# Column one-hots by single rows, routing read from PSUM, and W2 in products of 512 columns

## The diff under test

The copies of the logits from PSUM to SBUF are gone; the top two are found on PSUM itself. The two gate products go from VectorE to GpSimd, ahead of the labels. The columns' one-hots are made one row at a time with two scalars per partition (the place and the token). The high half of gelu meets both parts of W2 in one product of 512 columns, and y is put together from the two halves of the bank by two VectorE operations.

```diff
@@ VectorE, routing
-                lg = lgz[:, ts, NH:NH + NE]
+                v.wait_ge(lgt_done, h + 1)
+                lg = ps_lg[h][:, :].rearrange("p (t n) -> p t n", n=NP)[:, :, NH:NH + NE]
...
-            v.wait_ge(lgA_done, 1)
+            v.wait_ge(ch_in, 16)
+            nc.vector.tensor_copy(tok32[:, :], ch[:, C_TOK:C_TOK + 4 * NT:2]).then_inc(tok_done, 1)
             top_two(0)
-            v.wait_ge(lgt_done, 2)
-            nc.vector.tensor_copy(lgz[:, NT // 2:NT, :].rearrange("p t n -> p (t n)"), ps_lg[1][:, :]).then_inc(lgB_done, 1)
-            v.wait_ge(lgB_done, 1)
             top_two(1)
...
-            step(nc.vector.reciprocal(c[3], c[2]))
-            step(nc.vector.tensor_tensor(t8[:, :, :], both_te, prob[:, :, :], ALU.mult))
-            nc.vector.tensor_tensor(t8[:, :, :], t8[:, :, :], wide(c[3]), ALU.mult).then_inc(gates_done, 1)
+            nc.vector.reciprocal(c[3], c[2]).then_inc(psum_done, 1)
@@ GpSimd
+            pool.wait_ge(mask_done, 1)
+            pool.wait_ge(route_exp, 1)
+            step(nc.gpsimd.tensor_tensor(t8[:, :, :], both[:, :, :].rearrange("p e t -> p t e"), prob[:, :, :],
+                                         ALU.mult))
+            pool.wait_ge(psum_done, 1)
+            nc.gpsimd.tensor_tensor(t8[:, :, :], t8[:, :, :], c32[:, 3, :].unsqueeze(2).to_broadcast([P, NT, NE]),
+                                    ALU.mult).then_inc(gates_done, 1)
             labels()
@@ ScalarE
-                if g == 7:
-                    a.wait_ge(lgt_done, 1)
-                    nc.scalar.activation(lgz[:, 0:NT // 2, :].rearrange("p t n -> p (t n)"), ps_lg[0][:, :],
-                                         ACT.Copy).then_inc(lgA_done, 1)
@@ VectorE, one_hots(u)
-                nc.vector.tensor_tensor(pairs(oha[:, u % 2]), labelled(flat(colL[:, :, :]), NCOL), per_row(colA[:, k], NCOL),
-                                        ALU.is_equal).then_inc(cols_done, 1)
-                v.wait_ge(cols_done, u + 1)
-                nc.vector.tensor_tensor(pairs(ohv[:, u % 2]), pairs(oha[:, u % 2]), per_row(tok[:, k], NCOL),
-                                        ALU.mult).then_inc(ohv_done, 1)
+                for i in range(KB):
+                    q = KB * u + i
+                    ins = nc.vector.tensor_scalar(ohv[:, u % 2, i], flat(colL[:, :, :]), colA[:, q:q + 1], tok32[:, q:q + 1],
+                                                  ALU.is_equal, ALU.mult)
+                ins.then_inc(ohv_done, 1)
@@ TensorE, W2
-                        nc.tensor.matmul(ps_y[m], hi, w2s[:, half[m], c, D:2 * D], start=(c == 0), stop=False)
-                        nc.tensor.matmul(ps_y[m], hi, w2s[:, half[m], c, 0:D], start=False, stop=False)
-                        ins = nc.tensor.matmul(ps_y[m], lo, w2s[:, half[m], c, 0:D], start=False, stop=(c == KH - 1))
+                        nc.tensor.matmul(psz[:, m, :], hi, w2s[:, half[m], c, :], start=(c == 0), stop=False,
+                                         skip_group_check=True)
+                        ins = nc.tensor.matmul(psz[:, m, 0:D], lo, w2s[:, half[m], c, 0:D], start=False,
+                                               stop=(c == KH - 1), skip_group_check=True)
@@ VectorE, y
-                    nc.vector.tensor_scalar(y[:, m, :], ps_y[m], gate[:, n % 3, m:m + 1], None,
-                                            ALU.mult).then_inc(y_done, 1)
+                    nc.vector.tensor_scalar(y[:, m, :], psz[:, m, D:2 * D], gate[:, n % 3, m:m + 1], None,
+                                            ALU.mult).then_inc(ylo_done, 1)
+                    v.wait_ge(ylo_done, 2 * n + m + 1)
+                    nc.vector.scalar_tensor_tensor(y[:, m, :], psz[:, m, 0:D], gate[:, n % 3, m:m + 1], y[:, m, :],
+                                                   ALU.mult, ALU.add).then_inc(y_done, 1)
```

More of the change, by code:

```diff
@@ L102, in build @@
         ohr = sb("onehot_r", [P, 2, KB, P], F16, zone)
-        oha = sb("onehot_a", [P, 2, KB, NCOL], F16, zone)
         ohv = sb("onehot_v", [P, 2, KB, NCOL], F16, zone)
@@ L137, in build @@
         ez = sb("z_exp", [P, S], F32, zone)
-        lgz = sb("logits_z", [P, NT, NP], F32, zone)
         prob = sb("prob", [P, NT, NE], F32, zone)
@@ L146, in build @@
         posf = sb("pos_f", [P, NT, 2], F32, zone)
+        tok32 = sb("tok_f", [P, 2 * NT], F32, zone)
         posi = sb("pos_i", [P, NT, 2], I32, zone)
@@ L152, in build @@
         prefix = sb("mask_prefix", [P, NE, NT], BF16, zone)
-        colA = sb("place_col", [P, 2 * NT, 2], F16, zone)
+        colA = sb("place_col", [P, 2 * NT], F32, zone)
         colR = sb("place_row", [P, 2 * NT, 2], F16, zone)
@@ L200, in build @@
         ps_c = bank[3][:, :].rearrange("p (l i c) -> p l i c", l=2, c=HG * HD)
-        ps_y = [psz[:, 0, 0:D], psz[:, 1, 0:D]]
         ps_x = bank6
@@ L217, in build @@
         x0_in, = sems("x0_in")
+        ylo_done, = sems("ylo_done")
+        psum_done, = sems("psum_done")
         xT_in = sems("xT_in0 xT_in1")
@@ L221, in build @@
             "consts_done zpad_done stats_done aggr_done std_done rstd_done coef_done xn_done xnp_done")
-        tp_done, evac_done, lg_done, lgT_done, lgt_done, lgA_done, lgB_done, whi_done, wlo_done = sems(
-            "tp_done evac_done lg_done lgT_done lgt_done lgA_done lgB_done whi_done wlo_done")
+        tp_done, evac_done, lg_done, lgT_done, lgt_done, lgread_done, whi_done, wlo_done = sems(
+            "tp_done evac_done lg_done lgT_done lgt_done lgread_done whi_done wlo_done")
         vmm_done, vhi_done, vneg_done, vlo_done = sems("vmm_done vhi_done vneg_done vlo_done")
@@ L229, in build @@
         starts_done, label, labels_done = sems("starts_done label labels_done")
-        cols_done, ohv_done, rows_done, listmm_done, list_done, tiles_done = sems(
-            "cols_done ohv_done rows_done listmm_done list_done tiles_done")
+        tok_done, ohv_done, rows_done, listmm_done, list_done, tiles_done = sems(
+            "tok_done ohv_done rows_done listmm_done list_done tiles_done")
         g_in, g1_in, xtp_done, xhi_done, xlo_done, g1_done, gelu_done, glo_done, g2_done, y_done = sems(
@@ L701, in values @@
                 if i == 4:
-                    pe.wait_ge(lgB_done, 1)
+                    pe.wait_ge(lgread_done, 2)
                 elif i > 4:
@@ L970, in top_two @@
                     if i == 0:
-                        step(nc.vector.scalar_tensor_tensor(t8[:, ts, :], oh[:, ts, 0, :], -BIG, lg, ALU.mult, ALU.add))
+                        nc.vector.scalar_tensor_tensor(t8[:, ts, :], oh[:, ts, 0, :], -BIG, lg, ALU.mult, ALU.add
+                                                       ).then_inc(lgread_done, 1)
+                        v.wait_ge(lgread_done, h + 1)
                         left = t8[:, ts, :]
             z_max(0, 0, NJ // 2)
-            v.wait_ge(lgA_done, 1)
+            v.wait_ge(ch_in, 16)
+            nc.vector.tensor_copy(tok32[:, :], ch[:, C_TOK:C_TOK + 4 * NT:2]).then_inc(tok_done, 1)
             top_two(0)
-            v.wait_ge(lgt_done, 2)
-            nc.vector.tensor_copy(lgz[:, NT // 2:NT, :].rearrange("p t n -> p (t n)"), ps_lg[1][:, :]).then_inc(lgB_done, 1)
-            v.wait_ge(lgB_done, 1)
             top_two(1)
-            both_te = both[:, :, :].rearrange("p e t -> p t e")
             step(nc.vector.tensor_tensor(both[:, :, :], oh[:, :, 0, :].rearrange("p t e -> p e t"),
@@ L1030, in _ @@
             twice = [P, 2 * NT, 2]
-            step(nc.vector.tensor_copy(colA[:, :, :], pi.unsqueeze(2).to_broadcast(twice)))
-            step(nc.vector.scalar_tensor_tensor(colR[:, :, :], colA[:, :, :], -float(P),
+            step(nc.vector.tensor_copy(colA[:, :], pi))
+            step(nc.vector.scalar_tensor_tensor(colR[:, :, :], colA[:, :].unsqueeze(2).to_broadcast(twice), -float(P),
                                                 pf.unsqueeze(2).to_broadcast(twice), ALU.mult, ALU.add))
@@ L1045, in _ @@
             nc.vector.reciprocal(zst[:, 3:4], zst[:, 2:3]).then_inc(zrec_done, 1)
-            v.wait_ge(ch_in, 16)
+            v.wait_ge(tok_done, 1)
             v.wait_ge(xn_out, 16 * NJ)
-            tok = ch[:, C_TOK:C_TOK + 4 * NT].rearrange("p (k h) -> p k h", h=2)
             def pairs(rows):
```

## The computation

```python
x = L0_attn_x                                   # 4 x 1024 x 256
xn = layernorm(x)
# attention: one softmax per head over the sequence, rolled into a causal Toeplitz matrix
z = softmax(einsum('bse,he->bsh', xn, W_A) * SCALING, axis=1)
out = einsum('bhij,bjhd->bihd', toeplitz(z) * tril, xn @ W_V.T) @ W_O.T + b_O
# mixture of 8 experts, the best two of each token
probs = softmax(xn @ router_w.T); vals, idx = top_k(probs, 2)
for e in range(8):
    w = sum(where(idx == e, vals, 0))
    ffn += w * (gelu(xn @ w1[e].T) @ w2[e].T)   # 256 -> 1024 -> 256
return x + out + ffn
```

## The kernel as it stood

| What | Value |
|---|---|
| time, median of 3 | 517.14 us (516.09 to 517.25) |
| the profiled execution: its time, its span | 515.92 us, 514.1 us |
| PE busy | 497.0 us (97%) |
| DVE busy | 267.1 us (52%) |
| ACT busy | 252.7 us (49%) |
| POOL busy | 240.9 us (47%) |
| chain that ended last, share of PE | 86% |
| W1 products, L850 | 34% of the chain |
| W2 products, L878, L879, L880 | 11% of the chain each |
| y out of PSUM, L1179 | 66 operations, mean 481 ns |

### One profiled run, no edit

The page is one execution under the profiler, slowest core; times in us unless marked ns, Lnnn a source line. Parts: engine busy times, 40 slices in busy tenths (PEclk is TensorE's granted clock), DMA queues, the critical chain, the costliest instruction groups (busy, mean ns, idle before and its releaser), DMA issues.

```text
span 514.1 us, 13703 instructions
## 1 busy us (share of the span) xinstructions
PE 497.0 (97%) x4902; PEld 438.3 (85%) x4902; DVE 267.1 (52%) x567; ACT 252.7 (49%) x473; POOL 240.9 (47%) x205
## 2 busy tenths in 40 slices
PE   7999999999999999999999999999999999999993
PEld 6687789999899999999999999999999998888882
DVE  5799855444444555544555454444444455544331
ACT  3967664444344444555555555555544445544240
POOL 2807324444426354444545454545454454554552
PEclk9999999999999999999999999999999999999997
DMA  8995797999889898979798989998999865566654
GB/s 262 435 304 174 227 329 168 270 243 248 226 161 210 156 209 181 214 164 203 177 216 151 197 200 194 168 196 188 202 171 197 193 125 104 84 84 84 85 86 64
DMA packets 91601, 97.03 MB, mean 189 GB/s; under 512 B 40320, under 2 KB 70656, under 8 KB 91456
## 3 DMA queue, kind: packets, MB, share of 16 engines
q1 hardware_dynamic: 73840, 69.20, 52.9%
q0 software_dynamic: 17696, 26.91, 30.7%
HBM read 69.97 MB, written 22.19 MB: 179 GB/s over the span
## 4 chain that ended last, share of the span: by engine, by line
PE 86%; DVE 6%; DMA 2%; POOL 2%; issue 1%; ACT 1%; SPq 0%; POOLq 0%; DVEq 0%
PE bank L850 34%; PE bank L878 11%; PE bank L879 11%; PE bank L880 11%; PE bank L760 6%; PE bank L826 6%; PE bank L763 3%; PE bank L817 2%; DVE stats L905 1%; DMA x_normed<-x 1%; DMA x_sorted<-xn_table,list 1%; PE bank L708 1%; POOL out L457 1%; DVE onehot_v L1074 0%; DVE onehot_r L1067 0%
## 5 line engine op out<-in xcount | busy, mean ns | idle before, releaser
L850 PE MATMUL bank<-xT_split,w1s 128*128 128x256 bf16 (+1 forms) x1632 | 181.8, 270 | 0.9 <-issue 0.9
L645 ACT ACTIVATE gelu<-bank 128x512 f32<-128x512 f32 x132 | 78.8, 597 | 204.6 <-PE bank L850 203.9
L850 PEld LDWEIGHTS bank<-xT_split,w1s 128*128 x1632 | 156.4, 98 | 20.2 <-issue 1.4
L1157 DVE TENSOR_TENSOR gelu_lo<-gelu,gelu_hi 128x512 bf16<-128x512 f32 x132 | 91.6, 694 | 124.8 <-ACT gelu_hi L646 124.8
L424 POOL DMA_INDIRECT x_sorted<-xn_table,list x72 | 87.4, 1213 | 130.2 <-DVE gate L1132 106.5
L880 PE MATMUL bank<-w2s,gelu_lo 128*128 x528 | 143.9, 273 | 0.0
L879 PE MATMUL bank<-w2s,gelu_hi 128*128 x528 | 143.9, 273 | 0.0
L878 PE MATMUL bank<-w2s,gelu_hi 128*128 x528 | 143.9, 273 | 0.0
L457 POOL DMA_INDIRECT out<-y,list x66 | 107.2, 1625 | 60.3 <-DMA out<-attn_rows 29.4
L646 ACT ACTIVATE gelu_hi<-bank 128x512 bf16<-128x512 f32 x132 | 78.2, 592 | 0.0
L1179 DVE TENSOR_SCALAR y<-bank,gate 128x256 f32<-128x256 f32 x66 | 31.7, 481 | 65.5 <-PE bank L880 60.6
(11 more groups left out here) (148 smaller groups left out, 464.5 us busy)
## 6 DMA issues: line engine op xcount, KB each, us to landing
toeplitz<-z_reversed SPq DMA_DIRECT2D x32, 1024.0 KB, 6.9
w_stage<-w1T SPq DMA_DIRECT2D x16, 512.0 KB, 5.0
w_stage<-w2T SPq DMA_DIRECT2D x16, 512.0 KB, 7.0
xn_table<-x_normed SPq DMA_DIRECT2D x8, 512.0 KB, 10.8
out<-attn_rows POOLq DMA_DIRECT2D x16, 256.0 KB
x_normed<-x SPq DMA_DIRECT2D x7, 512.0 KB, 8.1
x_sorted<-xn_table,list POOLq DMA_INDIRECT x72, 4.0
xT_split<-x_halves SPq DMA_TRANSPOSE x66
```

The source lines that it names most:

```text
L645: nc.scalar.activation(act[:, q % 2, :], ps_h[q][:, :], ACT.Gelu)
L850: ins = nc.tensor.matmul(o[:, rows], w1s[:, half[m], wl, k, c * P:(c + 1) * P], xT[:, n % 2, xl, k, rows], start=(k == 0 and wl + xl == 0) ...
L1157: nc.vector.tensor_tensor(gl[:, 2 * q:2 * q + 2, :].rearrange("p c n -> p (c n)"), act[:, q % 2, :], gh[:, 2 * q:2 * q + 2, :].rearrange(" ...
```

## Timing with the edit

Change in run time: +0.31%.

The kernel after the change takes 518.88 us (median of 10, 518.29 to 520.51), the one before on the same chips 517.29 us (median of 10). The ratio is 1.0031, with a 95% interval of 1.0020 to 1.0042: slower by 1.6 us.

A forecast was written before the change was run, and what follows sets the result against it. TensorE was taken to bound the kernel from tile to tile, with routing, labels, one-hots, list and first gather ahead. Routing -1.7, W2 -1.2, end +0.5, one-hots 0 gave -2.4 us: 517.1 to 514.8 us, range 513.0 to 517.0.

The forecast's parts named there:

- the price of a small operation: VectorE's column one-hots: operations without a wait start 0.08 us apart when tiny, giving 1.3 to 2.2 us a block, likeliest 1.6.
- the one-hots: Ahead of the tiles on VectorE: sixteen operations of 76 elements replace two wide ones; no change, with -1.2 to +2.4 us around it.
- a way to the other side: VectorE's one-hots: each small operation takes its whole 0.16 to 0.20 us, four blocks give back 5 us; slower had chance 0.10.
- W2: TensorE's W2 products in the tiles: two of 256 columns merge into one of 512; -1.2 us, beside +0.5 us on VectorE.
- Routing: Ahead of the tiles: copy gone, -0.7 us, gate products to GpSimd, 1.0 us sooner; labels and one-hots begin about 1.7 us earlier.
- the longer end: Behind the last W2 product: VectorE's second operation for a y half shows only there, +0.5 us.
- the forecast part: W2 products on TensorE: 528 fewer, at some 2.3 ns each beside their columns, give 1.2 us, an estimate.
- no gap of TensorE: From tile to tile: TensorE bounds the kernel and has no gap there.
- VectorE's second operation per y half: In the tiles: about 0.5 us for each y half, hidden between tiles because VectorE is half idle there.

## Looking back

### Why the prediction was wrong

The forecast was 514.8 us, 2.4 us less than before (its own terms, 517.1 - 2.4, give 514.7); the kernel came out 1.6 us slower, at 518.88 us (ratio 1.0031, 1.0020 to 1.0042).

**The main cause: the 64 small one-hot operations.** They stand on the path that sets the end, between GpSimd's labels and the list of tokens. Each starts 0.21 us after the one in front of it, so that a block of sixteen takes 3.4 us where two wide operations of 1,216 elements took 1.5 to 1.6 us; from the labels to the last one-hot the stage grew from 10.8 to 18.2 us. With the wide operations alone put back the kernel took 511.9 us, a ratio of 0.9907 to the kernel before (0.9887 to 0.9927) in place of 1.0031; the two ratios are 1.25% apart, about 6.4 us, and the first W1 product started at 67.09 us in place of 74.36 us, 7.3 us sooner. The times give some 1 us less than the traces; 0.8 us of it lies in the last two tiles, which take 13.1 us with the wide operations put back and 12.3 us after the change.

**The step that failed is the price of a small operation.** The prediction took the distance of 0.08 us between a tiny operation and the next one in the trace before as the floor, came to 1.3 to 2.2 us a block, and held the one-hots for neutral. That tiny operation, a reciprocal, reads no scalar from memory; the new ones read two, the place and the token of a row. Groups of 16 operations run by themselves show 0.09 us from start to start with both scalars in the instruction, 0.15 with one in memory and 0.21 with both, on 76 elements; 8 elements in place of 76 save only 0.02 us. Four blocks therefore lose about 4 x (3.4 - 1.5) = 7.6 us, where the prediction had 0 with +2.4 at most.

The prediction named a way to the other side: no overlap, each operation taking its whole 0.16 to 0.20 us, 5 us lost, about 520 us. The time came out near it, but by luck. The small operations do overlap (each lasts 0.30 us and the next starts 0.21 us after it), the one-hots lost 7.4 us and not 5, and a larger gain from W2 than forecast hid the difference.

The Vector Engine (DVE) Microarchitecture Reference of the Trainium skill, section 5.2 on measured stream behaviour, gives about 75 ns for each instruction beside its elements; the 8-element operations without scalars from memory agree with it, at 71 ns. By that figure sixteen would cost 1.2 us and their elements, an estimate. The other 0.12 us of each operation are those of its two scalars from memory, as the groups of 16 show.

**Routing: right, the sum in part by luck.** Without the copy of the logits and the two gate products the labels were to come 1.7 us sooner. In the chain before they ended at 46.11 us, after the change at 44.37, which is 1.7 us; but 0.2 us of it came with logits that were turned earlier (29.21 and 29.01 us). From the turned logits to the labels it is 16.9 us before and 15.4 us after, 1.5 us less, and 15.4 us too with the wide one-hots put back. Some 0.4 us of the saving was lost again at one VectorE copy, told at the end. GpSimd did the gate products in 0.84 and 0.63 us and then still waited 2.3 us for the labels' input.

**W2: right in direction, too small.** The forecast was -1.2 us for 528 products fewer and +0.5 us for the longer end, -0.7 us together. With W2 alone changed the kernel took 513.54 us against 516.61 us, a ratio of 0.9933 (0.9910 to 0.9957). The trace shows the forecast part: 31 tiles got 1.24 us shorter together. 48 W1 products of 256 columns take 5.24 us, 109.2 ns each at a granted clock of 2.4 GHz, 2.5 ns above 256 / 2.4. This is as the Trainium skill says in TensorE: Matmul & The Clock Gate, section "Wait — 56ns, not 53.3ns?": columns by 2.4 GHz and some 2.5 ns fixed. The remaining 1.5 us lie in the last two tiles, where the prediction saw no gap of TensorE. Their W1 products were not changed; 96 of them with 128 columns took 8.11 us before, 7.34 us with W2 alone, 7.74 us with the wide one-hots in the changed kernel and 6.96 us after the change, and a gap of 0.71 us ahead of the last W1 group is gone. With W2 merged more of the 96 start 56 ns apart (36 with W2 alone, 23 with the wide one-hots put back, 48 after the change, against 9 before); the others start 87 to 89 ns apart on average, and what slows them is open. The longer end cost less than 0.5 us: from the last W1 group's start to the end of the span lie 19.1 us before, 19.3 us both with W2 alone and after the change.

**VectorE's second operation per y half: free between the tiles, as forecast.** Its 66 operations take 31.9 us in all, and the spacing of the W1 groups still fell from 13.26 to 13.22 us per tile.

So the sum that the runs give is about -3 us from W2, -1.6 us from the routing (513.54 us with W2 alone, 511.9 us with W2 and the routing; the four times of the one are 512.04 to 514.36 us, of the other 511.15 to 512.00 us), and some +6.4 us from the one-hots.

### What to carry to other kernels

Before a wide elementwise operation on the critical path is cut into rows, price the small one by its fixed part and by its scalars from memory: here 0.07 us, and 0.06 us for each of up to two scalars, so that sixteen of 76 elements cost 3.4 us against 1.6 us for two wide operations of 1,216. Take the floor from a row of the same form, not from the smallest distance in the trace. And time the parts of a bundle alone: two of the three parts here bring 4.7 us that the third takes back with 1.6 us more.

### What the runs showed of the hardware

Two scalars read from memory cost VectorE's tensor_scalar 0.12 us of start-to-start distance, at 8 as at 76 and at 608 elements (0.192 against 0.071 us, 0.210 against 0.090, 0.348 against 0.227); one alone costs 0.06 us (0.150, on 76 elements).

The elements are cheap: from 76 to 608 of them the operation without scalars from memory grows by 0.137 us, 0.26 ns each. The Trainium skill, VectorE: DVE Perf Modes, section "The perf-mode tier table (the rule you actually need)", has this kind of operation on bf16 data in SBUF at four elements a cycle. At the 0.96 GHz that the page gives for VectorE in its Specifications that is 0.26 ns an element, an estimate, and the trace agrees, on f16.

One VectorE operation took three times as long while GpSimd worked. Timeline after the change:

```profile
35.53 0.17 DVE L1004 TENSOR_SCALAR per_expert_i<-per_expert_i 128x8 int32<-128x8 int32 x1
35.62 0.63 POOL L510 TENSOR_TENSOR route_t<-route_t,cols 128x256 f32<-128x256 f32 x1 [0.89 <-DVE cols L998]
35.74 0.54 DVE L1005 CAST per_expert<-per_expert_i 128x8 f32<-128x8 int32 x1
```

And the same copy before, with no work on GpSimd:

```profile
37.81 0.17 DVE L1004 CAST per_expert<-per_expert_i 128x8 f32<-128x8 int32 x1
```

The copy of 8 elements took 0.54 us in place of 0.17 and ended at 36.28 us, 0.03 us behind GpSimd's gate product. It happened alike with the wide one-hots put back (0.54 us) and in a kernel with more small operations ahead of everything on VectorE (0.53 us). Not every operation pays this: a reduction on VectorE that ran beside GpSimd's first gate product (33.89 to 34.73 us) took 0.66 us, against 0.67 before. The longer copy is 0.37 us on the chain, given back from what the move of the gate products saved; no run isolates it.
